# Two pieces of VectorE and ScalarE work changed in the first 16 message pieces of a graph network kernel

**Trace summary.** The page is one execution under the profiler, slowest core; times in us unless marked ns, Lnnn a source line. Parts: engine busy times, 40 slices in busy tenths (PEclk is TensorE's granted clock), DMA queues, the critical chain, the costliest instruction groups (busy, mean ns, idle before and its releaser), DMA issues. The chain is left out here.

```text
span 3978.8 us, 84770 instructions
## 1 busy us (share of the span) xinstructions
PE 3028.4 (76%) x18854; PEld 2210.5 (56%) x18855; DVE 2935.9 (74%) x7589; ACT 2230.4 (56%) x6097; POOL 2700.5 (68%) x2634
## 2 busy tenths in 40 slices
PE   6864888888888999999999956767773676676650
PEld 2321344444436777777777745656663566666650
DVE  7997999989985555455445529999996588788758
ACT  1421999999985666666666659989993000000004
POOL 3887777777776777777777730048887777777760
PEclk8975999999999999999999978888886889888875
DMA  7333333333335888888888894467765333333241
GB/s 196 117 96 93 101 100 104 97 104 101 100 97 183 262 259 260 263 260 261 261 262 259 262 234 180 190 202 261 272 223 139 76 79 79 78 79 78 68 45 33
DMA packets 314700, 637.93 MB, mean 160 GB/s; under 512 B 54382, under 2 KB 188567, under 8 KB 306551
## 3 DMA queue, kind: packets, MB, share of 16 engines
q0 software_dynamic: 99440, 246.85, 24.0%
q1 hardware_dynamic: 172984, 266.76, 21.2%
q10 hardware_dynamic: 42192, 123.38, 8.3%
HBM read 424.53 MB, written 212.24 MB: 160 GB/s over the span
## 5 line engine op out<-in xcount | busy, mean ns | idle before, releaser
L367 POOL DMA_INDIRECT rec_d<-arena x830 | 891.8, 1074 | 312.4 <-issue 312.1
L853 POOL DMA_INDIRECT arena<-b_tab,arena x880 | 841.0, 956 | 291.0 <-issue 260.0
L767 PE MATMUL psum<-arena 128*128 128x440 f16 x3360 | 675.4, 355 | 42.6 <-ACT arena L461 39.4
L874 DVE TENSOR_TENSOR arena<-psum,arena 128x512 f32<-128x512 f32 x440 | 283.8, 686 | 561.1 <-DMA arena<-b_tab,arena 322.5
L964 PE MATMUL psum<-weT,arena 128*128 128x256 f32 x1760 | 551.7, 396 | 56.6 <-DVE arena L874 53.1
L461 ACT ACTIVATE arena<-arena 128x128 f16<-128x128 f16 x1680 | 561.5, 386 | 0.0
L626 DVE TENSOR_SCALAR arena<-iota_t,arena 128x880 f16<-128x880 f16 x840 | 501.0, 661 | 58.4 <-PE psum L767 55.8
L767 PEld LDWEIGHTS psum<-arena 128*128 128x128 f16 x3360 | 322.0, 99 | 390.8 <-DVE arena L626 62.6
L1441 DVE TENSOR_TENSOR arena<-psum,arena 128x258 f32 x880 | 375.2, 426 | 156.4 <-PE psum L1547 147.9
L1547 PE MATMUL psum<-arena,x_sb 128*128 128x129 f32 x2304 | 328.9, 310 | 188.8 <-DVE x_sb L1449 83.0
L967 PE MATMUL psum<-arena 128*128 x2640 | 435.9, 274 | 0.0
(11 more groups left out here) (235 smaller groups left out, 6062.6 us busy)
## 6 DMA issues: line engine op xcount, KB each, us to landing
z_d<-arena ACTq DMA_DIRECT2D x220, 512.0 KB
arena<-z_d SPq DMA_DIRECT2D x44, 2560.0 KB
arena<-rec_d SPq DMA_DIRECT2D x220, 260.0 KB, 3.5
arena<-in_edge_attr SPq DMA_DIRECT2D x83, 640.0 KB
arena<-early_d SPq DMA_DIRECT2D x34, 516.0 KB
arena<-b_tab,arena POOLq DMA_INDIRECT x880
rec_d<-arena POOLq DMA_INDIRECT x831, 1.9
early_d<-arena POOLq DMA_DIRECT2D x9, 1032.0 KB
```

Source lines behind the costliest of these rows:

```text
L367: nc.gpsimd.indirect_dma_start(rec_rows, bass.IndirectOffsetOnAxis(e_idx[:, s, k:k + 1], 0), e_buf[:, s, k, :], None).then_inc(s_es[s], 16)
L767: last = nc.tensor.matmul(bank(4 + 2 * k + h)[:, 0:HALF], hot_lane[:, s, k, :], hot_tile[:, s, h * HALF:(h + 1) * HALF], start=start, stop ...
L853: nc.gpsimd.indirect_dma_start(bg[:, s, k, :], None, b_tab, bass.IndirectOffsetOnAxis(rec[:, s, k, H:H + 1].bitcast(I32), 0)).then_inc(s_b ...
```

**Timings so far.**

| | before |
|---|---|
| median of three executions | 3978.81 us |
| the profiled execution: time, span | 3980.53 us, 3978.8 us |
| busy over the whole span: PE, DVE, ACT, POOL | 76%, 74%, 56%, 68% |
| mean granted TensorE clock | 0.896 of full |
| 2400 to 2500 us, front pieces: PE, DVE, ACT, POOL busy | 72.42, 93.28, 99.77, 0.00 us of 100 |
| 2700 to 2800 us, later pieces: PE, DVE, ACT, POOL busy | 74.03, 94.49, 98.71, 83.23 us of 100 |

**Reference program.**

```python
# 6250 nodes, 106250 edges, 128 features
z = concatenate([node[src], node[dst], edge], axis=1) @ W.T + b       # 256 columns
z = (z - mean) * rsqrt(var + eps) * gamma + beta                      # over all edges
msg = sigmoid(z[:, :128]) * softplus(z[:, 128:])
agg = zeros_like(node).at[src].add(msg)
...                                                                   # residual, layernorm, second layer
```

**Modification.** For the first 16 pieces alone (`front`), four one-hots of a group are made by one VectorE comparison of 512 columns with both operands broadcast, in place of four of 128 columns; and v is scaled and shifted by VectorE, at the head of its step, in place of ScalarE. The other 28 pieces are as they were, except that ScalarE's loop is split in two at piece 16.

```diff
+        FRONT = CS * PAUSE
...
                     for i in range(2):
                         if i == 0 and not first:
                             copies(c - 2, (j - 2) % CS)
-                    for i in range(2):
+                    for i in range(0 if front else 2):
                         v = chunk_half(j + i, 1)
                         wait(act, s_q, c + (i + 1))
                         nc.scalar.activation(v, v, ACT.Identity, bias=bn_t[:, 1:2], scale=bn_s[:, 1:2]).then_inc(s_v, 1)
                     for i in range(2):
+                        if front:
+                            wait(act, s_q, c + (i + 1))
                         nc.scalar.activation(ex[:, i, :, :], ex[:, i, :, :], ACT.Ln, bias=stat[:, 6:7]).then_inc(s_lg, 1)
...
-                def hots(c, g):
+                def hots(c, g, front):
                     wait(dve, s_sc, c * CG + (g - CG + 1))
+                    if front:
+                        nc.vector.tensor_tensor(hotf[:, g, :, :], srcloc[:, bass.ds((c * CG + g) * YG, YG)].unsqueeze(2).broadcast_to([P, YG, P]),
+                                                iota1.unsqueeze(1).broadcast_to([P, YG, P]), ALU.is_equal).then_inc(s_hf, 1)
+                        return
                     for k in range(YG):
                         t = (c * CG + g) * YG + k
                         last = nc.vector.tensor_scalar(hotf[:, g, k, :], iota1, srcloc[:, bass.ds(t, 1)], None, ALU.is_equal)
                     last.then_inc(s_hf, 1)
...
                     u, v = chunk_half(j, 0), chunk_half(j, 1)
+                    if front:
+                        dve.wait_ge(s_q, c + 1)
+                        nc.vector.tensor_scalar(v, v, bn_s[:, 1:2], bn_t[:, 1:2], ALU.mult, ALU.add).then_inc(s_v, 1)
                     dve.wait_ge(s_lg, c + 1)
                     dve.wait_ge(s_v, c + 1)
                     nc.vector.scalar_tensor_tensor(v, ex[:, j % 2, :, :], -1.0, v, ALU.mult, ALU.max).then_inc(s_spl, 1)
```

More of the change, by code:

```diff
@@ L1006, in build @@
         assert EARLY_TILES == (PAUSE * CS - 1) * CG * YG
+        FRONT = CS * PAUSE
         def chunks(eng, step, pause=None, after_steps=0):
             for c in range(CS):
-                step(c, c, 0)
+                step(c, c, 0, True)
             with eng.Fori(1, PAUSE) as it:
                 for j in range(CS):
-                    step(CS * it + j, j, it)
+                    step(CS * it + j, j, it, True)
             if pause is not None:
                 for j in range(after_steps):
-                    step(CS * PAUSE + j, j, PAUSE)
+                    step(CS * PAUSE + j, j, PAUSE, False)
                 pause()
                 for j in range(after_steps, CS if after_steps else 0):
-                    step(CS * PAUSE + j, j, PAUSE)
+                    step(CS * PAUSE + j, j, PAUSE, False)
             with eng.Fori(PAUSE + (1 if after_steps else 0), CHUNKS // CS) as it:
                 for j in range(CS):
-                    step(CS * it + j, j, it)
+                    step(CS * it + j, j, it, False)
         def chunk_half(j, h):
@@ L1186, in _, with load @@
             def _(sp):
-                def load(c, j, it):
+                def load(c, j, it, front):
                     if isinstance(c, int) and c < AHEAD:
@@ L1278, in copies, with pair @@
                         nc.scalar.activation(msg[:, g, :], bank(r), ACT.Copy).then_inc(s_mc, 1)
-                def pair(c, j, it):
+                def pair(c, j, it, front):
                     first = isinstance(c, int) and c == 0
@@ L1302, in _ @@
                 for c in range(0, CS, 2):
-                    pair(c, c, 0)
-                with act.Fori(1, CHUNKS // CS) as it:
+                    pair(c, c, 0, True)
+                with act.Fori(1, PAUSE) as it:
                     for j in range(0, CS, 2):
-                        pair(CS * it + j, j, it)
+                        pair(CS * it + j, j, it, True)
+                with act.Fori(PAUSE, CHUNKS // CS) as it:
+                    for j in range(0, CS, 2):
+                        pair(CS * it + j, j, it, False)
                 for c in (CHUNKS - 2, CHUNKS - 1):
@@ L1367, in hots, with step @@
                     last.then_inc(s_hf, 1)
-                def step(c, j, it):
+                def step(c, j, it, front):
                     u, v = chunk_half(j, 0), chunk_half(j, 1)
+                    if front:
+                        dve.wait_ge(s_q, c + 1)
+                        nc.vector.tensor_scalar(v, v, bn_s[:, 1:2], bn_t[:, 1:2], ALU.mult, ALU.add).then_inc(s_v, 1)
                     dve.wait_ge(s_lg, c + 1)
@@ L1382, in step @@
                             add(c - 1, (j - 1) % CS, g, firsts[g])
-                        hots(c, g)
+                        hots(c, g, front)
                 nc.vector.memset(zerob, 0.0).then_inc(s_zw, 1)
```

**After the run.** New time over old: 1.0100, so slower.

| | before | after |
|---|---|---|
| median | 3979.08 us (8 executions) | 4020.05 us (7 executions) |
| ratio to before | | 1.0100, 95% interval 1.0088 to 1.0112 |
| span of the profiled execution | 3978.8 us | 4023.9 us |
| busy over the span: PE, DVE, ACT, POOL | 76%, 74%, 56%, 68% | 75%, 73%, 55%, 67% |
| mean granted TensorE clock | 0.896 | 0.888 |

One of the seven executions after, 7685.40 us long, was in a slow state and is left out of the ratio; the other six lie between 4013.60 and 4022.40 us.

What follows compares the result with a forecast made beforehand. ScalarE was taken as the limit before, VectorE nearly so. VectorE's +0.9 us a piece, up to 0.4 more, cost 14 to 21 us over sixteen pieces; with 5 us back, about 13 us later: 3992 us, range 3977 to 4004.

Steps and rivals of the forecast that it cites:

- ScalarE is the limit before, and VectorE has less than 0.4 us a piece to spare: Front pieces before: ScalarE busy 99.77 us of 100, 13.43 us a piece; VectorE within 0.4 us of being the limit.
- The wait for ScalarE that vanishes, -0.4 us: Front pieces: VectorE's waits for ScalarE, 0.62 and 0.16 us in two pieces, disappear, saving 0.4 us a piece.
- v costs VectorE 1.5 us a piece: Scaling v on VectorE: 2560 columns at L1387's rate take about 1.4 us, 1.5 with L1373's wait for it.
- The one-hots' gain is kept in the last group only: Wide one-hot saves 0.2 us a group, but TensorE's alternation paces the adds, so only the last group's 0.2 counts.
- Sum at VectorE, +0.9 us a piece, so 14.3 us a piece: VectorE's front pieces: +1.5 for v, -0.2 for one-hots, -0.4 for the vanished wait, about +0.9 us a piece.
- Up to 0.4 us more if TensorE runs each piece's first groups at the lower clock: First groups of each front piece: TensorE, idle for longer, may run at the lower clock, adding up to 0.4 us.
- 5 us come back at the start of the stage: Stage start: the first pair's logarithm comes two scalings, 5 us, earlier, with VectorE idle then.
- The rest shifts as a whole: After piece 16: the pause lets ScalarE catch up either way, so the rest moves about 13 us later.

**Why the prediction was wrong.**

The prediction was 3992 us, in a range of 3977 to 4004, slower being the likelier side. The kernel went that way, but to 4020 us: three times the forecast loss.

**The main cause.** After the change TensorE has nothing to do for 6.0 to 6.2 us ahead of the transposes of each front piece from the third on (a piece is 20 tiles of 128 edges), where in the kernel before it was 0.8 to 4.4 us. It then starts the piece at the lower clock level, 0.50, for about 6 us in the late pieces, and VectorE's adds wait for its products: 42.2 us over the 16 pieces, for 8.2 before. With TensorE kept at 1.00 by 26 extra products of a zero matrix ahead of each piece, these pieces took 224.7 us instead of 259.6, and the whole kernel 3983.09 us instead of 4020.05. So 34.9 of the 45.3 us that the front pieces lost go when the clock stays up. It is the move of v that brings this about: with v alone moved the kernel took 4020.78 us. The other 10.3 us, from 214.4 to 224.7, are what is left of v's 1.99 us a piece on VectorE after what came back: at full clock the adds of a piece are 5.6 us apart from first to last, while before they were 5.5 to 7.0, since the kernel before, too, had low stretches (3 us in the piece examined). What the kernel before would gain from extra products wasn't tried. At the start of the stage some 5 us come back.

Step by step:

- *ScalarE is the limit before, and VectorE has less than 0.4 us a piece to spare.* Right in substance: with the one-hots alone shortened VectorE was busy 6 us in 100 less and the time, 3976.66 us, did not clearly change; with v moved, ScalarE was busy 72.82 us in 100 and nothing came of its relief, as VectorE had no such reserve.
- *The wait for ScalarE that vanishes, -0.4 us.* Too much: it was read from waits of 0.62 and 0.16 us, each standing ahead of a softplus, and only the second lies within the 26.87 us of the two pieces. From the eighth piece on VectorE didn't wait for ScalarE at all.
- *v costs VectorE 1.5 us a piece.* Too low: 1.87 us for the operation and about 0.1 for the wait. The rate was taken from an operation with a constant on one run of 6272 columns. This one has two scalars from memory and five rows. By the 1.047 ns a column that lie between operations of 512 and 2560 columns (681 and 2825 ns), two halves of 1280 columns leave a fixed 0.27 us of the 1.606 us that it took when it was walked as two equal halves; the operation with a constant leaves 0.08 by the same working. The odd number of rows adds another 0.27.
- *The one-hots' gain is kept in the last group only.* Nearly right: not even that was kept. With v alone moved the time was that of both changes together, 4020.78 us for 4020.05. From the last add to the next softplus the wide one-hot does save 0.18 us (3.18 for 3.36), but the adds of a late piece are then 8.21 us apart instead of 8.03, and the piece stays at 17.06.
- *Sum at VectorE, +0.9 us a piece, so 14.3 us a piece.* Its size came true at full clock, 14.42 us where TensorE was kept busy, but by luck. v was 0.5 us dearer and the vanished wait smaller; against that the adds were 5.6 us apart, and 6.3 in the mean of the two pieces that the sum was read from.
- *Up to 0.4 us more if TensorE runs each piece's first groups at the lower clock.* This is the step that failed. The mechanism was right and its size was not: it cost 17.06 - 14.42 = 2.64 us a piece. The prediction gives no working for the 0.4. It is about half of the 0.87 us between two neighbouring pieces before, one that began at the full clock (adds 5.82 us apart) and one with 3 us at the lower level (6.69). After the change the low stretch was 6 us, and it came in every late piece.
- *5 us come back at the start of the stage.* Right in size, as the logarithm began 8.66 us after the first sigmoid of v (2380.10 to 2388.76) instead of 13.47 (2373.99 to 2387.46). In the profiled execution it was hidden: the stage began 2.5 us later, and that sigmoid waited for the last stores 7.57 us for 3.91. The medians agree with the whole: 45.3 - 5 = 40, and 41 were measured.
- *The rest shifts as a whole.* Right: from the pause to the end 1373.0 us, before 1374.5.

What isn't settled: why the pieces fall into a fixed length of 17.06 us with v in five rows, and wander between 15.2 and 16.8 with v 0.27 us shorter. The first pattern also stands in the kernel with v alone moved, the second in two executions of the kernel with the shorter v, but no experiment here moved the clock's switching by itself. Nor is it shown how much of the longer idle stretch comes of v's place at the head of VectorE's step (1.99 us with the wait for it) and how much of ScalarE's relief: before, TensorE waited about 2 us for ScalarE's copies in every other piece, and so had work left while VectorE made the message.

**What to carry to other kernels.**

Before moving work to an engine, ask who stands idle while it is done there. If that is TensorE, and the engine that receives the work next waits for its products, count with the lower clock in the coming stretch, and don't take the low stretch seen today as the longest there can be. In this loop 0.27 us less in one VectorE operation was worth 13 us over 16 pieces, three times itself, and extra products that nobody needs made the changed kernel 37 us faster. An order that puts VectorE's new work where TensorE has products to run might avoid the idle stretch; that wasn't tried. An operation sped up on an engine that next waits for another brought nothing here, as the one-hots showed.

**What the runs showed of the hardware.**

- VectorE's operation with one input and two scalars, on 2560 columns of f32 in SBUF: 1873 ns as 5 rows of 512, 1606 ns as 2 x 5 x 256. The order in which the same elements are walked was worth 14%.
- A comparison of two broadcast operands, 128x512 f32, took 681 ns, as the add of 512 columns (688); four comparisons of 128 columns with a scalar took 0.86 us together.
- 26 products of 512 columns by a zero matrix took 5.78 us at clock 1.00, and 26 of them a piece, 15 times, cost the kernel nothing that is visible: it became 37 us faster.
- The late pieces repeated within 0.02 us (17.05 to 17.07) in the kernel after and in the one with v alone moved, over five and ten pieces in a row.
- With 16 extra products a piece, a piece of 83 TensorE products took 14.41 us where the granted clock was 1.00 throughout and 16.07 us where it fell within the piece (mean 0.89); TensorE had stood idle for 2.8 us ahead of the transposes in both kinds.
